# A DLRM tower on eight cores: right factors of layer 0 laid by DMA from the third chunk on, and layer 0 there in three rounded passes

## Chip, cores and metric

The kernel runs on all 8 cores of one Trainium2 chip, each with its own 128 samples. The time is the device time in microseconds of the slowest core, median over runs. Every core runs the same program, so the profile of the slowest stands for all.

## What is computed

```python
e = stack([tbl_f[ids[:, f]] for f in range(39)], axis=1)       # (1024, 39, 16)
def cin_layer(X0, Xi, W, b):                                   # W: (128, 39 * Fi)
    return einsum('hjk,bjd,bkd->bhd', W.reshape(128, 39, Fi), X0, Xi) + b[None, :, None]
x1 = cin_layer(e, e, W0, b0);  x2 = cin_layer(e, x1, W1, b1);  x3 = cin_layer(e, x2, W2, b2)
z = concatenate([x1.sum(2), x2.sum(2), x3.sum(2)], axis=1)
h = maximum(concatenate([z, dense_ctx], axis=1) @ W_top1 + b_top1, 0)
h = maximum(h @ W_top2 + b_top2, 0);  y = h @ W_top3
```

All in float32. The change is in layer 0, the first `cin_layer`, which needs all products e_j * e_k of a sample's 39 fields.

## The kernel before

A core has 128 samples x 16 dimensions = 2048 columns, cut into 16 groups of 128 and into five chunks (`CHUNKS`): group 0, groups 1 to 4, 5 to 8, 9 to 12, and 13 to 15. A chunk is 128, 512, 512, 512 and 384 columns wide. Engines are TensorE (PE), VectorE (DVE), ScalarE (ACT), GpSimd (POOL) and SyncE (SP), each with its own program; they meet at semaphores.

Layer 0 of a chunk (`q`): PE copies the fields three times over into 117 rows of PSUM with a selection matrix (`spread`, L838), and ACT keeps that as the left factors `l0_left` (L516). Seven more spreads (t = 0 to 6) bring the fields shifted by 3t, 3t+1 and 3t+2 as right factors; DVE multiplies left by right, straight out of PSUM, into `products[:, t]` (L692), and PE contracts each product with the weights `w0_sb` into `x1_ps` (`layer0`, L853), as one float32 matrix product that the profile shows as two records. ACT and DVE then keep `x1_ps` as a rounded part `x1_hi` and a rest `x1_lo` (fp32r, L542 and L702), and DVE sums it (L708).

Layer 1 of a group (`layer1`, L869): ten banks of 512 columns (the last 384), each three rounded passes, hi*hi, hi*lo and lo*hi, into a ring of six PSUM banks. A bank is read either by ACT (`scale_bank`, L549: four scalings by a field's value into `scaled`) or by DVE (four accumulations into `acc`, L752). ACT has banks 0, 2, 4, 6, 8 up to group 8 and 1, 3, 5, 7 from group 9 on; DVE has the rest. POOL adds ACT's banks in SBUF (L454), folds them with `acc` to `x2` (L468), and makes `diag`. PE contracts `x2` of group g with `diag` behind bank 0 of group g+2 (`contract`, L895), and ACT keeps the result (L563).

While layer 1 of one chunk runs, layer 0 of the next is made in its gaps. The order is written out by hand: `Plan` gives, by (group within the chunk, bank), behind which bank PE does a spread or a product of layer 0, and where DVE multiplies. DVE does an entry of a bank that is ACT's ahead of its own next bank, and the other way round. `LATER` serves chunks three to five:

```python
LATER = Plan({(0, 3): (0,), (0, 7): (1,), (1, 3): (2,), (1, 7): (3,), (2, 3): (4,), (2, 7): (5,), (3, 3): (6,), (3, 7): (LEFT,)},
             {(0, 3): (0,), (0, 7): (1,), (1, 3): (2,), (1, 7): (3,), (2, 3): (4,), (2, 7): (5,), (3, 3): (6,)},
             {(0, 6): (0,), (1, 0): (1,), (1, 6): (2,), (2, 0): (3,), (2, 6): (4,), (3, 0): (5,), (3, 6): (6,)},
             (3, 6), (3, 7), (3, 9))
```

All spreads of these chunks, the contractions and two `lay` steps (L843, the fields turned for ACT and DVE) share one PSUM bank, `g_ps`: each waits until its last user was read (`last(*which)`). SP's queue loads everything; its last long piece of work is `w2` in three pieces (L399), each behind the landing of one before.

Of the kernel before, what the change touches and what calls it, by code (L numbers as in the profile page):

```python
# [20 lines left out]
B, F, D, H = 1024, 39, 16, 128  # L21
# [58 lines left out]
NBANK = -(-F // JB)  # L80
# [48 lines left out]
class Plan:  # L129
    def __init__(self, spread, multiply, layer0, keep_x1_hi, keep_x1_lo, sum_x1):  # L130
        self.spread, self.multiply, self.layer0 = spread, multiply, layer0
        self.keep_x1_hi, self.keep_x1_lo, self.sum_x1 = {keep_x1_hi: (0,)}, {keep_x1_lo: (0,)}, {sum_x1: (0,)}


# [37 lines left out]
def spread_to(q, t=NT0 - 1):  # L172

    return (NT0 + 1) * q + t + 2

# [14 lines left out]
def build(nc, a, y_out):  # L190
# [9 lines left out]
    with ctx:  # L200
        def sb(name, shape, dt=fp32):
            return ctx.enter_context(nc.sbuf_tensor(name, shape, dt))
# [171 lines left out]
        def _(sp):  # L374
# [96 lines left out]
        def _(act):  # L471
# [142 lines left out]
        def _(dve):  # L614
# [160 lines left out]
        def _(pe):  # L775
# [311 lines left out]
```

## Time and profile before

| | us |
|---|---|
| median of 3 runs (lowest, highest) | 212.97 (212.9, 213.32) |
| the profiled execution | 213.65 |
| its span on the slowest core, 4 | 211.8 |
| spans of the cores | 205.8 to 211.8 |
| busy on core 4: PE / weight loads / DVE / ACT / POOL | 196.1 / 152.7 / 136.1 / 111.9 / 131.5 |

The span runs from the first to the last instruction of a core; the execution's own time has some 1.9 us around it. A matmul's row shows its duration with the pipeline's end, so neighbouring rows overlap: how much of PE a pass takes is the distance between starts. The same holds on DVE and ACT in part.

### The profile page before, as it was taken

To read this page: it belongs to the slowest core of one execution; us is meant where nothing else is said; L and a number is where in the kernel's file an instruction comes from. 1 tells how busy PE (TensorE), PEld (TensorE's weight loads), DVE (VectorE), ACT (ScalarE), POOL (GpSimd) and SP (SyncE) were. 2 spreads that over 40 slices of the span, in tenths; PEclk is the share of its full clock that TensorE was granted. 3 is DMA by queue.
4 is the path that set the end of the run, shared out by engine and by line. 5 is a ranking of instruction groups with operands and counts; after the bars stand their busy time and mean duration, and the time that the engine had idled before them with its cause. 6 is when DMAs were issued, how large, how long until landed. Compare 5 with 4: busy or idle time off the path is not lost.

```text
span 211.8 us, 3029 instructions; the slowest of 8 cores (205.8 to 211.8 us)
## 1 busy us (share of the span) xinstructions
PE 196.1 (93%) x892; PEld 152.7 (72%) x892; DVE 136.1 (64%) x438; ACT 111.9 (53%) x359; POOL 131.5 (62%) x145
## 2 busy tenths in 40 slices
PE   5960979999999999999999999999999999999995
PEld 4850869666567767777677777677777778887994
DVE  2579725546556747678575767987878899876001
ACT  3524442333665656787765668546264755784002
POOL 2777350124667877779897978876767489884000
PEclk9997575599999999999999999999999999999999
DMA  5889300854400000000000000000000000000000
GB/s 136 211 241 353 71 0 2 255 161 162 164 0 0 2 0 0 5 0 0 2 0 3 0 0 2 0 0 0 3 0 0 3 2 3 0 0 0 3 0 0
DMA packets 3414, 9.45 MB, mean 45 GB/s; under 512 B 1099, under 2 KB 1484, under 8 KB 3398
## 3 DMA queue, kind: packets, MB, share of 16 engines
q1 hardware_dynamic: 2774, 8.87, 13.8%
q0 software_dynamic: 480, 0.12, 0.9%
q10 hardware_dynamic: 144, 0.26, 0.4%
q8 instruction: 7, 0.11, 0.3%
q14 instruction: 9, 0.07, 0.1%
HBM read 9.25 MB, written 0.00 MB: 44 GB/s over the span
## 4 chain that ended last, share of the span: by engine, by line
PE 77%; POOL 7%; ACT 4%; issue 4%; DMA 3%; DVE 3%
PE y_ps L893 16%; PE y_ps L885 16%; PE y_ps L890 15%; PE x_ps L859 12%; POOL emb L415 7%; PE y_ps L998 4%; PE g_ps L841 4%; PE g_ps L902 4%; ACT scaled L556 3%; DMA emb<-in_tbl,ids_sb 2%; DMA ids_sb<-in_ids 2%; DVE acc L752 1%; PE y_ps L834 1%; DVE products L700 1%; PE y_ps L841 1%
## 5 line engine op out<-in xcount | busy, mean ns | idle before, releaser
L556 ACT ACTIVATE scaled<-y_ps,x_t 128x128 f32<-128x128 f32 x292 | 83.5, 369 | 58.2 <-PE y_ps L893 54.3
L752 DVE SCALAR_TENSOR_TENSOR acc<-y_ps,x_t,acc 128x128 f32<-128x128 f32 x300 | 84.5, 343 | 21.5 <-PE y_ps L893 20.3
L454 POOL TENSOR_TENSOR scaled<-scaled 128x512 f32<-128x512 f32 x57 | 73.4, 1288 | 39.3 <-ACT scaled L556 37.2
L885 PE MATMUL y_ps<-w_hi,x_hi 128*128 128x512 f32 (+1 forms) x160 | 73.6, 460 | 0.4 <-ACT x_hi L546 0.4
L893 PE MATMUL y_ps<-w_hi,x_lo 128*128 128x512 f32 (+1 forms) x160 | 63.1, 394 | 0.1
L890 PE MATMUL y_ps<-w_lo,x_hi 128*128 128x512 f32 (+1 forms) x160 | 62.7, 392 | 0.0
L885 PEld LDWEIGHTS y_ps<-w_hi,x_hi 128*128 128x128 f32 x160 | 30.6, 191 | 12.4 <-issue 3.5
L890 PEld LDWEIGHTS y_ps<-w_lo,x_hi 128*128 128x128 f32 x160 | 30.6, 191 | 10.7 <-issue 4.4
L893 PEld LDWEIGHTS y_ps<-w_hi,x_lo 128*128 128x128 f32 x160 | 30.4, 190 | 7.7 <-DVE x_lo L705 1.3
L859 PE MATMUL x_ps<-products,w_sb 117*128 117x512 f32 (+2 forms) x70 | 32.0, 555 | 0.0
L700 DVE TENSOR_TENSOR products<-l_left,g_ps 117x512 f32<-117x512 f32 (+2 forms) x28 | 17.3, 619 | 5.3 <-PE g_ps L841 5.3
L415 POOL DMA_INDIRECT emb<-in_tbl,ids_sb x15 | 14.8, 985 | 7.4 <-issue 4.3
L859 PEld LDWEIGHTS x_ps<-products,w_sb 117*128 117x128 f32 x70 | 14.4, 223 | 3.2
L841 PE MATMUL g_ps<-xs,sel 78*117 78x512 f32 (+2 forms) x33 | 15.4, 468 | 1.2 <-ACT g_sb L563 0.7
L446 POOL TENSOR_TENSOR diag<-x_t,consts 128x312 f32<-128x312 f32 x15 | 10.9, 728 | 7.0 <-ACT x_t L528 7.0
L747 DVE SCALAR_TENSOR_TENSOR acc<-y_ps,x_t,b_rows 128x128 f32<-128x128 f32 x16 | 5.6, 347 | 12.9 <-PE y_ps L893 12.3
L458 POOL TENSOR_TENSOR scaled<-scaled 128x256 f32<-128x256 f32 x16 | 11.8, 735 | 1.3
L464 POOL TENSOR_TENSOR scaled<-scaled,acc 128x256 f32<-128x256 f32 x15 | 11.1, 741 | 1.2
L780 PE MATMUL g_ps<-h 128*128 128x128 f32 x24 | 4.9, 393 | 7.4 <-DVE w_lo L668 7.4
L902 PE MATMUL g_ps<-diag,x 128*128 128x320 f32 x32 | 11.2, 432 | 0.0
L841 PEld LDWEIGHTS g_ps<-xs,sel 78*117 78x117 f32 x33 | 6.5, 196 | 5.6 <-ACT g_sb L563 2.4
L780 PEld LDWEIGHTS g_ps<-h 128*128 128x128 f32 x24 | 4.7, 303 | 7.6 <-DVE w_lo L668 7.6
(106 smaller groups left out, 159.4 us busy)
## 6 DMA issues: line engine op xcount, KB each, us to landing
w_sb<-in_w SPq DMA_DIRECT2D x3, 832.0 KB, 4.4
g_sb<-in_w SPq DMA_DIRECT2D x2, 768.0 KB, 9.6
wt_sb<-in_wt SPq DMA_DIRECT2D x1, 768.0 KB, 5.3
w_sb<-in_tables SPq DMA_DIRECT2D x1, 640.0 KB, 7.7
w_sb<-in_tables SPq DMA_DIRECT2D x1, 512.0 KB, 6.6
g_sb<-in_w SPq DMA_DIRECT2D x1, 512.0 KB, 9.2
wt_sb<-in_wt SPq DMA_DIRECT2D x1, 512.0 KB, 5.4
g_sb<-in_w SPq DMA_DIRECT2D x1, 448.0 KB
```

Of the source, the lines that this page charges most:

```text
L415: pool.indirect_dma_start(out=emb[:, n, :], out_offset=None, in_=a[f"tbl_{ORDER[n]}"], in_offset=bass.IndirectOffsetOnAxis(ap=ids_sb[:, n: ...
L454: nc.gpsimd.tensor_tensor(total, total, scaled[:, k, n, :], ALU.add).then_inc(pool_step, 1)
L458: nc.gpsimd.tensor_tensor(total[:, 0:2 * H], total[:, 0:2 * H], total[:, 2 * H:], ALU.add).then_inc(pool_step, 1)
L556: end = nc.scalar.activation(scaled[:, g % 2, i, m * H:(m + 1) * H], y_ps[:, (NBANK * g + n) % YRING, m * H:(m + 1) * H], ACT.Copy, scale= ...
L700: nc.vector.tensor_tensor(products[:, t, 0:w], l0_left[:, q % 2, 0:w], spread_bank(q, t)[0:P0, 0:w], ALU.mult).then_inc(products_made, 1)
L752: nc.vector.scalar_tensor_tensor(into, y, x, into, ALU.mult, ALU.add).then_inc(stepped, 1)
L841: mm(spread_bank(q, t)[0:P0, 0:w], sel[:, 1 + t, :], xs[:, at:at + w], start=True, stop=True).then_inc(spread_made, 1)
L859: mm(x1_ps[:, 0:WIDTH[q]], w0_sb[:, t, :], products[:, t, 0:WIDTH[q]], start=t == 0, stop=t == NT0 - 1).then_inc(products_used, 1)
L885: mm(out, hi, w1_hi[:, cols], start=True, stop=False)
L890: mm(out, hi, w1_lo[:, cols], start=False, stop=False)
L893: mm(out, lo, w1_hi[:, cols], start=False, stop=True).then_inc(y_made, 1)
L902: mm(g_ps[:, 0:FS * SB], x2[:, g % 2, :], diag[:, g % 2, :, :].rearrange("c j b -> c (j b)"), start=True, stop=True).then_inc(g_made, 1)
```

## The change

From the third chunk on (`LAID_FROM = 2`) PE does no spreads but that of the left factors. SP copies the right factors within SBUF: three DMAs for each t, of 39 rows each, from `l0_left` into `products[:, t]`, when the left factors are kept and the former product was used (63 DMAs in all). DVE multiplies in place. Each product is then split: ACT rounds it (`split_hi`), DVE subtracts (`split_lo`), into rings of three tiles, and PE makes three rounded passes with the weights split likewise once. The plan places the steps of product t at banks 1+5t (multiply, round), 3+5t (subtract) and 5+5t (layer 0), counted through the groups of the chunk.

```diff
+SPLIT_FROM = 2
+PRING = 3
+LAID_FROM = 2
+def at(m):
+    return divmod(m, NBANK)
-LATER = Plan({(0, 3): (0,), (0, 7): (1,), (1, 3): (2,), (1, 7): (3,), (2, 3): (4,), (2, 7): (5,), (3, 3): (6,), (3, 7): (LEFT,)},
-             {(0, 3): (0,), (0, 7): (1,), (1, 3): (2,), (1, 7): (3,), (2, 3): (4,), (2, 7): (5,), (3, 3): (6,)},
-             {(0, 6): (0,), (1, 0): (1,), (1, 6): (2,), (2, 0): (3,), (2, 6): (4,), (3, 0): (5,), (3, 6): (6,)},
-             (3, 6), (3, 7), (3, 9))
+STEP = 5
+LATER = Plan({at(15): (LEFT,)},
+             {at(1 + STEP * t): (t,) for t in range(NT0)},
+             {at(5 + STEP * t): (t,) for t in range(NT0)},
+             at(35), at(37), at(39),
+             {at(3 + STEP * t): (t,) for t in range(NT0)})
...
+            for q in range(LAID_FROM, Q):
+                sp.wait_ge(left_kept, q + 1)
+                for t in range(NT0):
+                    sp.wait_ge(products_used, NT0 * (q - 1) + t + 1)
+                    for i in range(ND):
+                        first = ND * t + i
+                        sp.dma_start(products[i * F:(i + 1) * F, t, 0:WIDTH[q]],
+                                     l0_left[first:first + F, q % 2, 0:WIDTH[q]]).then_inc(right_laid[t], 16)
             sp.wait_ge(out_kept, 1)
...
+            act.wait_ge(w0_folded, 1)
+            nc.scalar.activation(w0_hi[:, :, :], w0_sb[:, :, :], ACT.Copy).then_inc(w0_hi_made, 1)
+
+            def split_hi(q, t):
+                i = split_count(q, t)
+                act.wait_ge(products_made, NT0 * q + t + 1)
+                if i >= PRING:
+                    act.wait_ge(products_used, NT0 * SPLIT_FROM + i - PRING + 1)
+                w = WIDTH[q]
+                nc.scalar.activation(products_hi[:, i % PRING, 0:w], products[:, t, 0:w], ACT.Copy).then_inc(products_hi_made, 1)
...
             def multiply(q, t):
 
+                w = WIDTH[q]
+                if q >= LAID_FROM:
+                    dve.wait_ge(right_laid[t], 16 * ND * (q - LAID_FROM + 1))
+                    nc.vector.tensor_tensor(products[:, t, 0:w], l0_left[:, q % 2, 0:w], products[:, t, 0:w], ALU.mult).then_inc(products_made, 1)
+                    return
...
+            def split_lo(q, t):
+                i = split_count(q, t)
                 w = WIDTH[q]
+                dve.wait_ge(products_hi_made, i + 1)
+                nc.vector.tensor_tensor(products_lo[:, i % PRING, 0:w], products[:, t, 0:w], products_hi[:, i % PRING, 0:w].bitcast(fp32),
+                                        ALU.subtract).then_inc(products_lo_made, 1)
...
             for t in range(EARLY):
                 multiply(1, t)
+            dve.wait_ge(w0_hi_made, 1)
+            nc.vector.tensor_tensor(w0_lo[:, :, :], w0_sb[:, :, :], w0_hi[:, :, :].bitcast(fp32), ALU.subtract).then_inc(w0_lo_made, 1)
...
+                i = split_count(q, t)
+                hi, lo = products_hi[:, i % PRING, 0:WIDTH[q]], products_lo[:, i % PRING, 0:WIDTH[q]]
+                pe.wait_ge(products_hi_made, i + 1)
+                if i == 0:
+                    pe.wait_ge(w0_lo_made, 1)
+                mm(out, w0_hi[:, t, :], hi, start=first, stop=False)
+                mm(out, w0_lo[:, t, :], hi, start=False, stop=False)
+                pe.wait_ge(products_lo_made, i + 1)
+                mm(out, w0_hi[:, t, :], lo, start=False, stop=last).then_inc(products_used, 1)
```

The order on PE in group 6, from the product of layer 0 behind the contraction to bank 3; names are of tiles, out<-in; before:

```order
L859 MATMUL x_ps<-products,w_sb 128x512
L885 MATMUL y_ps<-w_hi,x_hi 128x512
L890 MATMUL y_ps<-w_lo,x_hi 128x512
L893 MATMUL y_ps<-w_hi,x_lo 128x512
L885 MATMUL y_ps<-w_hi,x_hi 128x512
L890 MATMUL y_ps<-w_lo,x_hi 128x512
L893 MATMUL y_ps<-w_hi,x_lo 128x512
L885 MATMUL y_ps<-w_hi,x_hi 128x512
L890 MATMUL y_ps<-w_lo,x_hi 128x512
L893 MATMUL y_ps<-w_hi,x_lo 128x512
L841 MATMUL g_ps<-xs,sel 117x512
```

and with the change:

```order
L934 MATMUL x_ps<-products_hi,w_hi 128x512
L935 MATMUL x_ps<-products_hi,w_lo 128x512
L937 MATMUL x_ps<-products_lo,w_hi 128x512
L963 MATMUL y_ps<-w_hi,x_hi 128x512
L968 MATMUL y_ps<-w_lo,x_hi 128x512
L971 MATMUL y_ps<-w_hi,x_lo 128x512
L963 MATMUL y_ps<-w_hi,x_hi 128x512
L968 MATMUL y_ps<-w_lo,x_hi 128x512
L971 MATMUL y_ps<-w_hi,x_lo 128x512
L963 MATMUL y_ps<-w_hi,x_hi 128x512
L968 MATMUL y_ps<-w_lo,x_hi 128x512
L971 MATMUL y_ps<-w_hi,x_lo 128x512
```

The product of layer 0 (L859) is three passes now (L934 to L937), and behind bank 3, the last three rows, no spread follows (L841 before) but bank 4.

The order on DVE over group 6; before:

```order
L747 SCALAR_TENSOR_TENSOR acc<-y_ps,x_t,b_rows 128x128
L749 TENSOR_SCALAR acc<-y_ps,x_t 128x128
L752 SCALAR_TENSOR_TENSOR acc<-y_ps,x_t,acc 128x128 x6
L700 TENSOR_TENSOR products<-l_left,g_ps 117x512
L752 SCALAR_TENSOR_TENSOR acc<-y_ps,x_t,acc 128x128 x8
L700 TENSOR_TENSOR products<-l_left,g_ps 117x512
L752 SCALAR_TENSOR_TENSOR acc<-y_ps,x_t,acc 128x128 x3
```

and with the change:

```order
L813 SCALAR_TENSOR_TENSOR acc<-y_ps,x_t,b_rows 128x128
L815 TENSOR_SCALAR acc<-y_ps,x_t 128x128
L818 SCALAR_TENSOR_TENSOR acc<-y_ps,x_t,acc 128x128 x2
L748 TENSOR_TENSOR products<-l_left,products 117x512
L818 SCALAR_TENSOR_TENSOR acc<-y_ps,x_t,acc 128x128 x4
L761 TENSOR_TENSOR products_lo<-products,products_hi 117x512
L818 SCALAR_TENSOR_TENSOR acc<-y_ps,x_t,acc 128x128 x4
L748 TENSOR_TENSOR products<-l_left,products 117x512
L818 SCALAR_TENSOR_TENSOR acc<-y_ps,x_t,acc 128x128 x4
L761 TENSOR_TENSOR products_lo<-products,products_hi 117x512
L818 SCALAR_TENSOR_TENSOR acc<-y_ps,x_t,acc 128x128 x3
```

Two multiplies (L700) stand behind banks 3 and 7 before. Now each multiply (L748) has one bank less in front of it, and a subtraction (L761) follows a bank later, each with both sources in SBUF.

## Rows read from the trace of the kernel before

**Rows 1.** The page: busy time of each engine (share of the span), number of instructions

```profile
PE 196.1 (93%) x892; PEld 152.7 (72%) x892; DVE 136.1 (64%) x438; ACT 111.9 (53%) x359; POOL 131.5 (62%) x145
```

**Rows 2.** Busy time by stretch: length, busy us (count) of PE, PEld, DVE, ACT, POOL

```profile
55.10:94.60 39.50, 38.92 (x160) 28.78 (x161) 26.35 (x86) 24.95 (x85) 30.40 (x32) 1.00 0.02 8
94.60:132.00 37.40, 37.40 (x151) 27.87 (x150) 26.10 (x86) 25.22 (x88) 30.91 (x32) 1.00 0.00 1
132.00:169.20 37.20, 36.50 (x150) 27.38 (x150) 30.11 (x100) 20.58 (x73) 25.99 (x28) 1.00 0.00 1
```

**Rows 3.** Timeline of PE, group 4: start us, duration us, engine, line, operation

```profile
91.55 1.02 PE L859 MATMUL x_ps<-products,w_sb 117*128 117x512 f32 x2
...
92.64 0.39 PE L890 MATMUL y_ps<-w_lo,x_hi 128*128 128x512 f32 x1
...
93.11 0.40 PE L841 MATMUL g_ps<-xs,sel 78*117 78x512 f32 x1
```

**Rows 4.** Timeline of PE, around layer 0 of the fifth chunk

```profile
147.76 0.81 PE L859 MATMUL x_ps<-products,w_sb 117*128 117x384 f32 x2
...
148.64 0.39 PE L890 MATMUL y_ps<-w_lo,x_hi 128*128 128x512 f32 x1
...
149.10 0.34 PE L841 MATMUL g_ps<-xs,sel 78*117 78x384 f32 x1
149.28 0.39 PE L885 MATMUL y_ps<-w_hi,x_hi 128*128 128x512 f32 x1
```

**Rows 5.** Timeline of PE, the spread behind bank 3 of group 11

```profile
154.25 0.39 PE L893 MATMUL y_ps<-w_hi,x_lo 128*128 128x512 f32 x1
154.81 0.43 PE L841 MATMUL g_ps<-xs,sel 78*117 78x384 f32 x1 [0.16 <-ACT g_sb L563]
```

**Rows 6.** Waits of PE's weight loads, 55.1 to 169.2 us: total, times, longest

```profile
PEld g_ps L850 <- DVE products L700: 1.3, 2, 0.7
```

**Rows 7.** Timeline of DVE, group 1

```profile
58.52 1.13 DVE L752 SCALAR_TENSOR_TENSOR acc<-y_ps,x_t,acc 128x128 f32<-128x128 f32 x4 [0.28 <-PE y_ps L893]
59.57 0.68 DVE L700 TENSOR_TENSOR products<-l_left,g_ps 117x512 f32<-117x512 f32 x1
60.16 1.12 DVE L752 SCALAR_TENSOR_TENSOR acc<-y_ps,x_t,acc 128x128 f32<-128x128 f32 x4
```

**Rows 8.** Timeline of PE, group 1

```profile
58.32 0.40 PE L841 MATMUL g_ps<-xs,sel 78*117 78x512 f32 x1
```

**Rows 9.** Groups by shape: a DVE subtraction of two SBUF tiles, count, busy, mean ns

```profile
L668 DVE TENSOR_TENSOR w_lo<-g_sb,w_hi 128x512 fp32r<-128x512 f32 x8 | 5.1, 691 | 0.0
```

**Rows 10.** Timeline of ACT, group 0

```profile
52.62 0.60 ACT L521 ACTIVATE l_left<-g_ps 117x512 f32<-117x512 f32 x1 [1.22 <-PE g_ps L841]
```

**Rows 11.** Busy by stretch, columns as in rows 2, then clock, DMA share, GB/s

```profile
56.00:57.00 1.00, 1.00 (x5) 0.82 (x6) 1.00 (x4) 0.59 (x3) 0.88 (x2) 1.00 0.06 16
```

**Rows 12.** Timeline of SP's queue

```profile
36.85 0.42 SPq L394 DMA_DIRECT2D dense_sb<-in_dense  x1
```

**Rows 13.** The page's DMA issues: size, median us from issue to landing

```profile
w_sb<-in_w SPq DMA_DIRECT2D x3, 832.0 KB, 4.4
```

**Rows 14.** Timeline of DVE and POOL, 19 to 22 us, in the start-up

```profile
19.56 0.55 DVE L672 TENSOR_TENSOR emb_x<-emb,emb_x 128x384 fp32r<-128x384 f32 x1
19.60 1.33 POOL L415 DMA_INDIRECT emb<-in_tbl,ids_sb  x1 [0.30 <-issue]
...
20.03 2.53 DVE L668 TENSOR_TENSOR w_lo<-g_sb,w_hi 128x512 fp32r<-128x512 f32 x4
21.23 0.95 POOL L415 DMA_INDIRECT emb<-in_tbl,ids_sb  x1 [0.30 <-issue]
```

**Rows 15.** Timeline of POOL, group 4's last add of a bank and its result

```profile
95.47 1.29 POOL L454 TENSOR_TENSOR scaled<-scaled 128x512 f32<-128x512 f32 x1 [1.17 <-ACT scaled L556]
...
98.47 0.46 POOL L468 TENSOR_TENSOR x<-scaled 128x128 f32<-128x128 f32 x1
```

**Rows 16.** Timeline of PE, the contraction of group 4

```profile
104.16 0.70 PE L902 MATMUL g_ps<-diag,x 128*128 128x320 f32 x2
```

More of the change, by code:

```diff
@@ L129, with __init__ @@
 class Plan:
-    def __init__(self, spread, multiply, layer0, keep_x1_hi, keep_x1_lo, sum_x1):
-        self.spread, self.multiply, self.layer0 = spread, multiply, layer0
+    def __init__(self, spread, multiply, layer0, keep_x1_hi, keep_x1_lo, sum_x1, split_lo=()):
+        self.spread, self.multiply, self.layer0, self.split_lo = spread, multiply, layer0, dict(split_lo)
         self.keep_x1_hi, self.keep_x1_lo, self.sum_x1 = {keep_x1_hi: (0,)}, {keep_x1_lo: (0,)}, {sum_x1: (0,)}
+def at(m):
+    return divmod(m, NBANK)
 EARLY = 2
@@ L172, in spread_to, with split_count @@
 def spread_to(q, t=NT0 - 1):
-    return (NT0 + 1) * q + t + 2
+    return (NT0 + 1) * min(q, LAID_FROM) + max(q - LAID_FROM, 0) + t + 2
+def split_count(q, t):
+    return NT0 * (q - SPLIT_FROM) + t
 CONTRACT_AT = 0
@@ L238, in build @@
         w0b_sb = sb("w0b_sb", [P0, NT0, H])
+        w0_hi = sb("w0_hi", [P0, NT0, H], fp32r)
+        w0_lo = sb("w0_lo", [P0, NT0, H], fp32r)
         w1_hi = sb("w1_hi", [H, F * H], fp32r)
@@ L252, in build @@
         products = sb("products", [P0, NT0, N])
+        products_hi = sb("products_hi", [P0, PRING, N], fp32r)
+        products_lo = sb("products_lo", [P0, PRING, N], fp32r)
         x1_hi = sb("x1_hi", [H, 2, N], fp32r)
@@ L335, in build @@
         w0_folded = sem("w0_folded")
+        w0_hi_made = sem("w0_hi_made")
+        w0_lo_made = sem("w0_lo_made")
         w1_hi_made = sem("w1_hi_made")
@@ L341, in build @@
         left_kept = sem("left_kept")
+        right_laid = [sem(f"right_laid{t}") for t in range(NT0)]
         products_made = sem("products_made")
         products_used = sem("products_used")
+        products_hi_made = sem("products_hi_made")
+        products_lo_made = sem("products_lo_made")
         x1_hi_made = sem("x1_hi_made")
@@ L573, in keep_due @@
                 if q is not None:
+                    if q >= SPLIT_FROM:
+                        for t in find(way.multiply, r, act_banks(g), n):
+                            split_hi(q, t)
                     if LEFT in find(way.spread, r, act_banks(g), n) and q + 1 < Q:
@@ L698, in multiply @@
                     dve.wait_ge(products_used, NT0 * (q - 1) + t + 1)
+                nc.vector.tensor_tensor(products[:, t, 0:w], l0_left[:, q % 2, 0:w], spread_bank(q, t)[0:P0, 0:w], ALU.mult).then_inc(products_made, 1)
+            def split_lo(q, t):
+                i = split_count(q, t)
                 w = WIDTH[q]
-                nc.vector.tensor_tensor(products[:, t, 0:w], l0_left[:, q % 2, 0:w], spread_bank(q, t)[0:P0, 0:w], ALU.mult).then_inc(products_made, 1)
+                dve.wait_ge(products_hi_made, i + 1)
+                nc.vector.tensor_tensor(products_lo[:, i % PRING, 0:w], products[:, t, 0:w], products_hi[:, i % PRING, 0:w].bitcast(fp32),
+                                        ALU.subtract).then_inc(products_lo_made, 1)
             def keep_x1_lo(q):
@@ L724, in multiply_due @@
                         multiply(q, t)
+                    for t in find(way.split_lo, r, dve_banks(g), n):
+                        split_lo(q, t)
                     if find(way.keep_x1_lo, r, dve_banks(g), n):
@@ L857, in layer0 @@
                     pe.wait_ge(x1_summed, q)
-                pe.wait_ge(products_made, NT0 * q + t + 1)
-                mm(x1_ps[:, 0:WIDTH[q]], w0_sb[:, t, :], products[:, t, 0:WIDTH[q]], start=t == 0, stop=t == NT0 - 1).then_inc(products_used, 1)
+                out, first, last = x1_ps[:, 0:WIDTH[q]], t == 0, t == NT0 - 1
+                if q < SPLIT_FROM:
+                    pe.wait_ge(products_made, NT0 * q + t + 1)
+                    mm(out, w0_sb[:, t, :], products[:, t, 0:WIDTH[q]], start=first, stop=last).then_inc(products_used, 1)
+                    return
+                i = split_count(q, t)
[7 more added lines that the diff above has]
+                mm(out, w0_hi[:, t, :], lo, start=False, stop=last).then_inc(products_used, 1)
             def wait_read(m):
```

## Prediction

> **What bounds the kernel now.** I read the page's busy times first, then busy time by stretch, then the timelines of TensorE (PE), VectorE (DVE), GpSimd (POOL) and SyncE (SP). PE is busy 93% of the span and no other engine over 64% [rows 1]. The change acts while groups 1 to 12 run. Cut where layer 1 of the second, third and fourth chunk begins (I call these the stretches; each makes layer 0 of the next chunk), they take 39.5, 37.4 and 37.2 us; PE is busy nearly throughout, at full clock, with DVE at 26 to 30 us and POOL at 26 to 31 [rows 2]. So PE's own work sets the pace, and what is taken from its queue counts at its issue spacing, not at the durations of the rows, which overlap.
>
> **What leaves PE.**
> - Spreads. A rounded pass of 512 columns starts 0.235 us after the one before (two in 0.47, from 92.64 to 93.11) [rows 3]; one of 384 takes 0.18 (149.10 to 149.28) [rows 4]. Seven spreads go from each of three chunks: 14 x 0.235 + 7 x 0.18 = 4.5 us.
> - Layer 0. An fp32 product occupies PE from 91.55 to the second pass of the next bank at 92.64, less that bank's first pass: 1.09 - 0.235 = 0.855 [rows 3]. Three rounded passes take 3 x 0.235 = 0.70, so 14 x 0.155 = 2.2. At 384 columns 0.88 - 0.235 = 0.645 becomes 3 x 0.18 = 0.54 [rows 4]: 7 x 0.105 = 0.7.
> - Stalls. In groups 9 to 12 the spread after bank 3 waits for ScalarE (ACT) to empty the shared bank `g_ps`: the pass at 154.25 ends its turn at 154.485 and the spread starts at 154.81, 0.33 us late, four times: 1.3 [rows 5]. Two lays waited for DVE's product in the same bank, 1.3 us of weight-load idle in all [rows 6], which lies partly under matmuls: I take half, 0.6. Without spreads the bank is free at both.
> Together 9.3 us.
>
> **What is added.** DVE multiplies as before, but with both sources in SBUF, and subtracts once more for each of 21 products; ACT rounds once for each. A DVE subtraction of 512 lasts 0.69 [rows 9], an ACT copy of 512, the nearest row to its rounding, 0.60 [rows 10]. DVE gains 14 x 0.6 + 7 x 0.5 = 12 us in 114, which it has room for: 30.1 + 7 x 0.5 = 33.6 of about 34 in the third stretch, the tightest, where the old multiplies' waits are no part of its busy time. ACT gains as much and is at 25 of 37 at most [rows 2]. The weights' rounding (896 elements, on ACT and DVE before group 1) I cost at nothing: it falls in the start-up, where both wait for PE; without that cover it would be about 1 us.
>
> The wait that takes the place of the old one is the third pass, which needs the low part. For an even product, in the first two stretches, count from the end of PE's issue of bank 1. A bank reaches DVE 0.2 us later (bank 3's issue ends at 58.32 [rows 8], DVE starts at 58.52 [rows 7]). Four accumulations take 1.05 (58.52 to 59.57) and a product 0.6 (59.57 to 60.16) [rows 7]. Bank 1, multiply, bank 3, subtract: 0.2 + 1.05 + 0.6 + 1.05 + 0.69 = 3.6. PE meanwhile issues banks 2 to 5 (2.82) and the two high passes (0.47): it arrives at 3.3. So 0.3 late, with the wake 0.4. ACT's rounding ends at 0.2 + 1.05 + 0.69 + 0.60 = 2.5, before the first pass at 2.8. Odd products have a contraction and banks 7 to 9 and 0 in front and arrive with 0.9 to spare. In the third stretch PE's pass arrives about 0.3 after an even low part and just with an odd one. Four even products in each of two stretches: 8 x 0.4 = 3.2 us back. The bounds: 0 (DVE happens to run ahead) and 21 x 0.4 = 8.4 (every product late).
>
> The transfers. Left factors of the third chunk are kept at 53.2 [rows 10]; the last piece of `w2`, ahead in the same queue, has landed soon after 56, as transfer activity drops to 6% there [rows 11]. SP spends 0.42 us on one issue [rows 12], so three for the first product are out by 54.5, and all 21 by 62. The `w2` pieces move 832 KB in 4.4 us [rows 13]; at that rate three transfers of 80 KB take 1.3, to 57.5. The first multiply is due near 58.2, where DVE was at work on the group's early banks. I take 0.2 us of delay; the bounds are 0 and 1.5. Later ones have a whole chunk's time.
>
> **A port rule against the trace.** All 42 new or changed DVE operations have two SBUF inputs, which until now DVE has only in the start-up and at the end, and POOL adds SBUF tiles all through these chunks. The one place where the two meet shows little: the indirect DMA issue at 19.60, beside such DVE operations, lasts 1.33 instead of 0.95, the next at 21.23 is not longer, and DVE's own four subtractions run through at 0.63 each [rows 14]. By these nearest rows DVE waits 0 and POOL gets up to 0.38 longer for each: 3.5 a group, 1.3 us. POOL has that slack: its result of group 4 is ready at 98.93 [rows 15] and is first read at 104.16 [rows 16], 5.2 us, of which it would use some 3. So I take 0; the other end, a DVE operation that waits out whatever POOL is doing, is the first rival.
> The Trainium skill (SBUF — State Buffer, "Who interferes with whom") states that "a DVE instruction with two SBUF inputs contends with a GpSimd instruction that reads SBUF", and describes the shared pair as an exclusive lock held for the whole instruction. By that rule the sum would be that of the first rival; the rows of the start-up agree with some contention and do not show the full wait.
>
> **Sum.** -9.3 + 3.2 + 0.2 = -5.9 us. The profiled execution took 213.65, so 207.7; its runs' median is 212.97, 0.7 lower, so **207.0**. With the bounds of the low parts and of the transfers: 203.6 to 213.5.
>
> **Rivals.**
> 1. DVE and POOL exclude each other: slower. POOL's operations last 1.29 (adds of 512) and 0.46 to 0.74 [rows 15], and it runs 30.9 of 37.4 us [rows 2]. An operation of DVE that arrives at random finds it busy 0.83 of the time, with sum(d^2) / (2 sum d) = (4 x 1.66 + 1.8) / (2 x 7.8) = 0.54 left: 0.45 us a wait. Both waits lie on the way to PE's third pass. The eight even products of the first two stretches pay 0.9 each, 7.2; in the third four even ones 0.6 and three odd ones 0.9, 5.1. Sum -5.9 + 12.3: **219.4**. It decides from a mean wait w where 8 x 2w + 4 x (2w - 0.3) + 3 x 2w = 5.9, w = 0.24 us; at half the full wait the change is worth nothing. For it: POOL is busy where the products fall. Against: DVE's undisturbed subtractions [rows 14], and PE's delay lets DVE and POOL catch up.
> 2. The low parts are late without any port: DVE and ACT block on each other in order (ACT's rounding stands ahead of the scaling of bank 2, which feeds POOL, and DVE's subtraction ahead of its next bank), so that most of the 21 third passes wait 0.4 to 0.5 instead of eight. 13 more x 0.45 = 5.9: **212.9**, no change. For it: DVE has only 0.4 us of room in 34 in the third stretch. Against: most products have 0.3 to 0.9 of slack by the count above.
> 3. The transfers are late: 63 small ones between partitions, each with its landing time (an ordinary load lands after 4.4 us [rows 13]). If the first set comes at 60 instead of 58, DVE and then PE lose up to 1.5 us once: **208.5**. Nothing recurs, as the next sets have a chunk's time. This one stays inside the forecast's own range.
> That the change does not do what it says I rule out: the order of instructions shows the spreads gone from PE and three passes in place of one.
>
> **Chances.** The forecast with rival 3 has 0.48, its own range 205 to 210. Rival 1 has 0.37, with results from 214 to 221. Rival 2 and weak forms of rival 1 have 0.15, from 210 to 214. A measurement of this kernel tells 0.2%, 0.4 us, from no change. Faster: 0.48 and half of the middle, 0.55. Same: 0.06. Slower: 0.37 and 0.02, 0.39. The range of 8 in 10 has to reach into rival 1: **205 to 219.5**.
>
> **What would show it.** Right: in the profile after, PE passes of layer 0 at 0.235 spacing with no `g_ps` spread; the three stretches of rows 2 at about 38.0, 36.3 and 33.9 us; eight stalls of about 0.4 before a third pass; POOL's adds still at 1.29 and DVE's products at 0.68. Wrong by rival 1: third passes waiting 1 us and more on DVE's subtraction, DVE or POOL operations that last over 1 us longer or start late beside each other, and stretches of 39 us or more. By rival 2: waits of 0.4 at nearly all products with unchanged durations. By rival 3: a DVE wait for a transfer near 58 us over 1 us long.

## The result and the profile after

| | before | after |
|---|---|---|
| median, us (lowest, highest) | 213.14 (212.9, 213.94), 4 runs | 216.76 (216.39, 218.72), 4 runs |
| ratio of the two | | 1.0137, interval 1.0079 to 1.0196 |
| profiled execution / span on core 0, us | | 216.49 / 214.7 |

The change makes the kernel slower: by 3.6 us between the medians, by 2.9 (1.7 to 4.2) by the ratio, which is taken over undisturbed executions alone and so is not the quotient of the medians. The forecast was 6 us faster; the time lies within the range given.

The page after, busy times and the granted clock of PE in 40 slices of 5.4 us:

```profile
PE 195.4 (91%) x892; PEld 154.3 (72%) x892; DVE 155.1 (72%) x460; ACT 119.8 (56%) x381; POOL 142.0 (66%) x145
PEclk9999585699976999999999999999999999999999
```

DVE has 19 us more work where 12 were reckoned, and POOL, whose instructions the change does not touch, 10.5 more [rows 1]. The clock dips in slices 12 and 13, 59 to 70 us.

The three stretches of core 0, columns as in [rows 2]:

```profile
54.56:97.81 43.25, 40.45 (x159) 30.70 (x160) 31.71 (x92) 27.39 (x92) 31.77 (x31) 0.92 0.33 96
97.81:136.19 38.38, 36.82 (x151) 27.38 (x151) 33.79 (x93) 27.76 (x95) 35.72 (x33) 1.00 0.12 35
136.19:172.07 35.88, 35.05 (x151) 27.05 (x150) 35.08 (x107) 23.01 (x80) 29.41 (x30) 1.00 0.01 3
```

43.3, 38.4 and 35.9 us against the 38.0, 36.3 and 33.9 expected. Two things are wrong: something that happens once in the first stretch, and something of 2 us in each.

**The one-time loss.** Around the first laid product on core 0; timeline of DVE, then of PE:

```profile
57.11 0.60 DVE L818 SCALAR_TENSOR_TENSOR acc<-y_ps,x_t,acc 128x128 f32<-128x128 f32 x2
59.70 0.69 DVE L748 TENSOR_TENSOR products<-l_left,products 117x512 f32<-117x512 f32 x1 [1.98 <-DMA products<-l_left]
```

```profile
58.97 0.40 PE L971 MATMUL y_ps<-w_hi,x_lo 128*128 128x512 f32 x1
61.31 0.47 PE L934 MATMUL x_ps<-products_hi,w_hi 117*128 117x512 f32 x1 [1.94 <-ACT products_hi L612]
```

DVE waits 1.98 us for the transfer, and PE stands idle as long. Why the transfer is late is in SP's queue, and core 3 shows the other case (timelines of ACT and SP on core 0, then of DVE on core 3):

```profile
52.09 0.60 ACT L558 ACTIVATE l_left<-g_ps 117x512 f32<-117x512 f32 x1 [1.22 <-PE g_ps L907]
```

```profile
53.89 0.33 SPq L426 DMA_DIRECT2D w_sb<-in_w  x1
54.31 3.25 SPq L435 DMA_DIRECT2D products<-l_left  x4
```

```profile
57.13 0.73 DVE L748 TENSOR_TENSOR products<-l_left,products 117x512 f32<-117x512 f32 x1 [0.28 <-DMA products<-l_left]
```

The left factors are kept at 52.69, but SP's program has the last piece of `w2` first, which itself waits for the landing of the piece before and goes out at 53.89. So the first laid transfer leaves at 54.31, 1.6 us after it could have. On cores 2, 4 and 7 it leaves 3.0, 2.6 and 1.7 us late, on 1, 3, 5 and 6 at most 0.5. DVE's waits follow: 2.0, 3.7, 3.5 and 2.1 us on cores 0, 2, 4 and 7, and 0.8, 0.3, 1.0 and 0.6 on 1, 3, 5 and 6. Without the time lost in the queue, 0.3 to 1.0 us would be left on every core. Two things can make up that rest, and no run separates them: the transfers are under way together with 832 KB, and SP needs 0.8 us for each of them (four in 3.25).

After the idle time the clock falls (busy time by window on core 0; the column ahead of the last two is the granted clock):

```profile
53.00:57.00 4.00, 3.53 (x14) 2.23 (x13) 2.46 (x7) 2.62 (x9) 2.76 (x3) 1.00 0.54 170
57.00:60.00 3.00, 2.36 (x11) 1.55 (x9) 1.02 (x4) 0.03 (x1) 1.15 (x2) 1.00 0.66 230
60.00:65.00 5.00, 3.69 (x12) 2.95 (x13) 3.98 (x11) 3.09 (x10) 2.70 (x2) 0.67 0.37 105
65.00:70.00 5.00, 5.00 (x17) 4.02 (x15) 2.63 (x8) 3.13 (x11) 1.94 (x3) 0.65 0.34 97
70.00:75.00 5.00, 4.91 (x21) 3.51 (x19) 3.39 (x10) 2.64 (x10) 3.81 (x5) 1.00 0.17 48
```

From 65 to 70 us PE is busy all the time but gets 17 matmuls done; on core 3, at full clock, it does 20 in 4.77 us of the same window. On core 0 neighbouring passes start 0.42 us apart there, against 0.235 [rows 3]:

```profile
65.02 0.63 PE L971 MATMUL y_ps<-w_hi,x_lo 128*128 128x512 f32 x1
65.44 0.63 PE L963 MATMUL y_ps<-w_hi,x_hi 128*128 128x512 f32 x1
```

**The recurring loss.** Groups by shape from 60 to 173 us; DVE, then POOL:

```profile
L748 DVE TENSOR_TENSOR products<-l_left,products 117x512 f32<-117x512 f32 x14 | 14.6, 1045 | 2.0 <-DMA products<-l_left 2.0
L761 DVE TENSOR_TENSOR products_lo<-products,products_hi 117x512 fp32r<-117x512 f32 x14 | 10.0, 712 | 0.0
L748 DVE TENSOR_TENSOR products<-l_left,products 117x384 f32<-117x384 f32 x7 | 6.7, 956 | 0.0
```

```profile
L491 POOL TENSOR_TENSOR scaled<-scaled 128x512 f32<-128x512 f32 x44 | 60.0, 1363 | 17.9 <-ACT scaled L593 13.7 <-POOL scaled L491 0.5
L483 POOL TENSOR_TENSOR diag<-x_t,consts 128x312 f32<-128x312 f32 x11 | 11.6, 1056 | 0.0
```

DVE's in-place product takes 1.05 us on average, 0.69 when POOL is idle (59.70 above). POOL's add is 1.36 instead of 1.29 [rows 15]. Two meetings in full, DVE and then POOL:

```profile
104.94 1.43 DVE L748 TENSOR_TENSOR products<-l_left,products 117x512 f32<-117x512 f32 x1
143.93 0.55 DVE L748 TENSOR_TENSOR products<-l_left,products 117x384 f32<-117x384 f32 x1
```

```profile
104.53 1.29 POOL L491 TENSOR_TENSOR scaled<-scaled 128x512 f32<-128x512 f32 x1
105.96 1.57 POOL L491 TENSOR_TENSOR scaled<-scaled 128x512 f32<-128x512 f32 x1
144.04 1.59 POOL L491 TENSOR_TENSOR scaled<-scaled 128x512 f32<-128x512 f32 x1
```

Whichever starts first keeps its own time, and the other waits until it is through. The add of 104.53 takes its 1.29 and ends at 105.82; the product that started under it ends at 106.37, 0.55 later. The next add starts under that product and ends 1.16 behind it, at 107.53. At 143.93 the product is first and takes its own time, and the add is longer by 0.3. The wait stands inside the later one's row, so neither engine shows idle time. It is the same in all such meetings: of the 224 products and subtractions of 512 columns on the eight cores, 175 start with more than 0.15 us of a POOL operation left, and every one ends 0.55 to 0.56 us behind that operation; the other 49 take 0.67 to 0.69.

PE pays at the third pass and, for ACT's rounding, at the first (waits, 55 to 173 us: total, times, longest):

```profile
PEld x_ps L934 <- ACT products_hi L612: 3.3, 8, 0.6
PEld x_ps L937 <- DVE products_lo L761: 7.4, 13, 0.7
PE x_ps L937 <- DVE products_lo L761: 2.5, 9, 0.3
```

**The measure used below.** The start-up differs between cores by some microseconds, in every kernel. So I read two intervals between starts in the timeline of PE: *lead*, from the first pass of group 1's layer 1 to the first contraction, and the *spacings* of the first twelve contractions, in three parts (three, four and four spacings; each makes layer 0 of one chunk). The rest, 24.92 us to the last contraction, is the same in every kernel. Spacings agree between cores within 0.6 us.

| kernel | median, us | ratio to before (interval) | lead, us | spacings, us |
|---|---|---|---|---|
| before | 213.14; 214.4 to 214.9 beside the runs below | 1 | 10.5 | 29.9 + 37.5 + 36.9 = 104.3 |
| after | 216.76 | 1.0137 (1.0079, 1.0196) | 14.9, 10.8, 16.0, 10.3, 16.0, 11.0, 10.6, 15.1 (cores 0 to 7) | 29.5 + 38.4 + 35.4 = 103.3 |
| k1_ahead | 213.4 | 0.9934 (0.9908, 0.9959) | 10.30, all cores | 29.5 + 38.4 + 35.4 = 103.2 |
| k2_ahead_thin | 207.71 | 0.9691 (0.9579, 0.9803) | 9.88 | 29.0 + 36.8 + 33.2 = 99.0 |
| k3_before_thin | 214.92 | 0.999 (0.995, 1.0029) | 10.52 | 104.3 |
| k4_ahead_shift | 209.92 | 0.9736 (0.9658, 0.9814) | 9.44 | 27.7 + 36.5 + 36.1 = 100.4 |
| k5_laid_only | 208.5 | 0.9728 (0.9686, 0.977) | 9.61 | 28.4 + 36.1 + 34.0 = 98.6 |
| k6_split_only | 213.48 | no interval; before 214.37 | 10.33 | 30.2 + 37.8 + 35.8 = 103.8 |
| k7_mixed | 209.69 | 0.9743 (0.9686, 0.98) | 9.44 | 27.7 + 36.5 + 35.8 = 100.1 |
| k8_warm | 217.78 | 1.0167 (1.012, 1.0213) | 15.6, 11.7, 17.7, 15.6, 12.2, 11.7, 11.7, 11.7 | 103.2 |
| k9_idle | 217.91 | 1.0107 (1.0009, 1.0205) | 14.9 to 15.2, all cores | 103.1 to 103.7 |
| k10_idle_warm | 215.23 | 1.0006 (0.9971, 1.0042) | 12.12, all cores | 103.2 |
| k11_third | 207.28 | 0.9635 (0.9592, 0.9679) | 9.44 | 27.7 + 36.1 + 34.0 = 97.9 |

### The profile page after: what moved, and what is told of

It is laid out like the page before. It is cut to its first block, busy times and chain, and to the rows that moved or that the text cites. A ratio compares the mean times of both kernels' runs of the same rounds, so it can differ in the third digit from the quotient of the medians.

```text
span 214.7 us, 3137 instructions; the slowest of 8 cores (209.2 to 214.7 us)
## 1 busy us (share of the span) xinstructions
PE 195.4 (91%) x892; PEld 154.3 (72%) x892; DVE 155.1 (72%) x460; ACT 119.8 (56%) x381; POOL 142.0 (66%) x145
## 4 chain that ended last, share of the span: by engine, by line
PE 61%; DVE 22%; DMA 11%; issue 3%; ACT 2%; SPq 2%; ACTq 0%; DVEq 0%
PE y_ps L971 11%; PE y_ps L963 11%; PE y_ps L968 11%; DVE acc L818 6%; DVE products L748 5%; DMA w_sb<-in_w 5%; PE y_ps L1076 4%; PE x_ps L937 4%; PE g_ps L980 3%; DVE emb L692 3%; DVE products_lo L761 3%; DMA wt_sb<-in_wt 3%; PE g_ps L846 2%; PE y_ps L883 2%; DMA ids_sb<-in_ids 2%
## 5 line engine op out<-in xcount | busy, mean ns | idle before, releaser
L491 POOL TENSOR_TENSOR scaled<-scaled 128x512 f32<-128x512 f32 x57 | 76.7, 1345 | 32.0 <-ACT scaled L593 26.9
L963 PE MATMUL y_ps<-w_hi,x_hi 128*128 128x512 f32 (+1 forms) x160 | 66.6, 416 | 0.4 <-ACT x_hi L583 0.4
L612 ACT ACTIVATE products_hi<-products 117x512 fp32r<-117x512 f32 (+1 forms) x21 | 12.6, 601 | 27.3 <-DVE products L748 27.3
L748 DVE TENSOR_TENSOR products<-l_left,products 117x512 f32<-117x512 f32 (+1 forms) x21 | 21.3, 1015 | 2.0 <-DMA products<-l_left 2.0
L483 POOL TENSOR_TENSOR diag<-x_t,consts 128x312 f32<-128x312 f32 x15 | 14.5, 968 | 7.1 <-ACT x_t L565 7.1
L761 DVE TENSOR_TENSOR products_lo<-products,products_hi 117x512 fp32r<-117x512 f32 (+1 forms) x21 | 14.3, 682 | 0.0
L501 POOL TENSOR_TENSOR scaled<-scaled,acc 128x256 f32<-128x256 f32 x15 | 13.3, 889 | 1.2
L495 POOL TENSOR_TENSOR scaled<-scaled 128x256 f32<-128x256 f32 x16 | 12.1, 754 | 1.3
L934 PE MATMUL x_ps<-products_hi,w_hi 117*128 117x512 f32 (+1 forms) x21 | 10.4, 497 | 2.2 <-ACT products_hi L612 2.1
L937 PE MATMUL x_ps<-products_lo,w_hi 117*128 117x512 f32 (+1 forms) x21 | 9.6, 458 | 2.5 <-DVE products_lo L761 2.5
L927 PE MATMUL x_ps<-products,w_sb 117*128 117x128 f32 (+1 forms) x28 | 11.3, 527 | 0.0
## 6 DMA issues: line engine op xcount, KB each, us to landing
g_sb<-in_w SPq DMA_DIRECT2D x2, 768.0 KB, 10.5
g_sb<-in_w SPq DMA_DIRECT2D x1, 512.0 KB, 10.3
```

Of the source, the lines that this page charges most:

```text
L483: nc.gpsimd.tensor_tensor(diag[:, k, 0:F, :], x0_t[:, g, :].unsqueeze(2).broadcast_to([128, F, SB]), mask.unsqueeze(1).broadcast_to([128, ...
L491: nc.gpsimd.tensor_tensor(total, total, scaled[:, k, n, :], ALU.add).then_inc(pool_step, 1)
L761: nc.vector.tensor_tensor(products_lo[:, i % PRING, 0:w], products[:, t, 0:w], products_hi[:, i % PRING, 0:w].bitcast(fp32), ALU.subtract) ...
L937: mm(out, w0_hi[:, t, :], lo, start=False, stop=last).then_inc(products_used, 1)
L963: mm(out, hi, w1_hi[:, cols], start=True, stop=False)
```

## The experiments

Theory A: one half of the loss is the late first transfer, with the clock that falls after it; the other half is DVE and POOL making each other wait. Its rivals are named with each run.

**k1_ahead**: the third chunk's laid transfers go ahead of `w2`'s second and third piece.

```diff
-            for k in range(W2_PIECES):
+            load_w2(0)
...
             for q in range(LAID_FROM, Q):
                 sp.wait_ge(left_kept, q + 1)
...
+                if q == LAID_FROM:
+                    load_w2(1)
+                    load_w2(2)
```

> The change, with the third chunk's 21 x 3 transfers put ahead of the second and third piece of w2 in SP's queue. Theory A (the first product waits for transfers that stand behind w2, PE idles 2 to 4 us on the slower cores and its granted clock falls for some 7 us): the idle of DVE before its first in-place product (2.0 us on core 0, 3.7 on core 2 of the change) falls to under 0.5 on all cores, the granted clock stays at 1.00 from 45 us on, and the time falls by 5 to 7 us against the change, to 210 to 212. Rival (the transfers are slow by themselves, whatever stands ahead): the idle stays at 1 us or more and the clock still falls on some cores, 215 to 217. Both: the spacings of the contractions from the third on stay as in the change (103.3 us from that of group 0 to that of group 11).

The lead is 10.30 on all eight cores, and the clock is 1.00 from 53 to 75 us. The spacings do not move: 103.2. The wait and the fall of the clock are gone together, and the recurring loss stays. The time falls less than was expected, to 213.4 instead of 210 to 212: between the two ratios to the kernel before, 4.3 us.

**k2_ahead_thin** and **k3_before_thin**: k1_ahead, and the kernel before, with POOL's adds and folds on 8 columns instead of 512 and 256. (The other columns of these sums are left out.)

```diff
-                    nc.gpsimd.tensor_tensor(total, total, scaled[:, k, n, :], ALU.add)
+                    nc.gpsimd.tensor_tensor(total[:, 0:8], total[:, 0:8], scaled[:, k, n, 0:8], ALU.add)
```

> The same, with POOL's adds, folds and the add of acc cut to 8 of their 512 or 256 columns (so the sums of ACT's banks are left out but for 8 columns; the diag products and the last add of two halves stay). Theory B (DVE's operations with two SBUF inputs and POOL's adds lengthen each other): DVE's in-place product of 512 falls from a mean of 1.05 to 0.68 us, that of 384 from 0.96 to 0.55, and the contractions' 103.3 us fall to 99 to 101, as the delay before the third pass falls from 0.45 to under 0.35. Rival C (only the order of steps is late, no port): durations and spacings as in the run above, within 0.5 us.

> Control: the kernel before, with the same cut of POOL's adds (the sums of ACT's banks left out but for 8 columns). Both theories: no change of the contractions' spacing beyond 0.5 us (104.3 in all), DVE's products at 0.68 and 0.55, 212 to 213.5 us. If it falls as much as the run above does, POOL's adds hold PE by their own lateness and not through a port.

With POOL light, k1_ahead becomes shorter by 4.2 us of spacings and 0.4 of lead, the kernel before by nothing. So POOL's load costs time only in the changed kernel, where DVE reads two SBUF tiles. DVE's product and subtraction are at their own time again (groups by shape, k2_ahead_thin):

```profile
L764 DVE TENSOR_TENSOR products_lo<-products,products_hi 117x512 fp32r<-117x512 f32 x13 | 8.9, 682 | 0.0
L751 DVE TENSOR_TENSOR products<-l_left,products 117x512 f32<-117x512 f32 x12 | 8.2, 682 | 0.0
```

What is left before third passes is eight delays of some 0.33 us.

**k4_ahead_shift**: k1_ahead with layer 0 one bank later, so that the low part has more time.

```diff
-             {at(5 + STEP * t): (t,) for t in range(NT0)},
-             at(35), at(37), at(39),
+             {at(6 + STEP * t): (t,) for t in range(NT0)},
+             at(37), at(38), at(39),
```

> The first of these kernels, with layer 0 one bank later (6 + 5t; x1 kept at banks 37 and 38 of the chunk). Theory C (the third pass comes too early for its low part, whatever lengthens DVE): 11 delays of 0.22 to 0.49 us before a third pass go, and those before the first pass too, together 4 to 5 us less than the first kernel, 206 to 208. Rival B (DVE itself is the bound, as its lengthened operations fill it): the delays move to PE's waits for DVE's banks and it gains under 1.5 us.

The first two parts gain 1.7 and 1.8 us and the lead 0.9; the last loses 0.7. This version beats the kernel before by 2.6% (1.9 to 3.4), at 209.9 instead of the 206 to 208 hoped for. DVE and POOL still make each other wait (the product of 512 columns at 0.99). In the first two parts PE no longer pays for that at the third pass: one of fourteen is late, by 0.2 us. Three contractions, those of groups 5, 6 and 8, are late by 0.6 to 0.8 us instead (core 0); the profile does not show what they wait for.

**k5_laid_only** and **k6_split_only**: the two halves of the change, one at a time.

On k1_ahead, for k5_laid_only:

```diff
-SPLIT_FROM = 2
+SPLIT_FROM = 5
```

and on the changed kernel, for k6_split_only, with the spreads, products and lays placed by the new table (subtraction two banks, layer 0 four banks behind each spread):

```diff
-LAID_FROM = 2
+LAID_FROM = 5
+SPREADS = (3, 7, 13, 17, 23, 27, 33)
```

> k1_ahead with the right factors laid by DMA in chunks 3 to 5 as there, but layer 0 as one fp32 matmul in every chunk: no rounded copy, no subtract, no third pass. Theory A (VectorE and GpSimd lengthen each other where both work in SBUF, and the third pass passes that on to TensorE): one product operation on VectorE at 0.9 to 1.1 us with 40% of the exposure gone, and no third pass to hold up. The sum of the eleven spacings of the contraction loses the spreads (4.5 us) and most of the banks' stalls of before, gets nothing from layer 0: 98.5 to 100.5 us against 103.2 in k1_ahead and 104.3 before; time ratio to before 0.965 to 0.98. Theory B (the gain of the change lies in layer 0's rounded passes): layer 0 at 1.77 instead of 1.19 us, 23 times, gives 2.9 us more than k1_ahead needs and nothing back: 105 to 106 us, ratio 1.00 to 1.01.

> The other half alone: right factors spread by TensorE in every chunk as before (banks 3, 7, 13, 17, 23, 27, 33), and layer 0 in three rounded passes from the third chunk on, with the subtract two banks and layer 0 four banks behind the multiply. Nothing is laid, so no transfer is waited for and w2 comes as before: start of layer 1's second group to first contraction 10.3 to 10.8 on all cores. The multiply reads its right factor from PSUM: 0.69 us as before if it is the SBUF operand pair that GpSimd lengthens (theory A), the subtract at 0.68 to 0.8. TensorE gains at most 2.9 us in layer 0 and pays the third pass's waits: theory A expects a sum of spacings of 102.5 to 105 (ratio 0.985 to 1.005); theory B (the passes carry the gain) 99 to 101, ratio 0.97 or lower.

Laying alone gives 5.7 us of spacings and 0.9 of lead: 2.7% faster, though DVE's in-place product still takes 0.86 us. It is one operation, and nothing hangs closely on it. The split passes alone give 0.7 us of their 2.9. So it is not contention alone: the three passes, which need a rounding and a subtraction between the product and PE, earn little with laid factors or without. k6_split_only also shows which operand matters. DVE, then POOL:

```profile
105.38 0.68 DVE L756 TENSOR_TENSOR products<-l_left,g_ps 117x512 f32<-117x512 f32 x1
```

```profile
105.07 0.73 POOL L484 TENSOR_TENSOR diag<-x_t,consts 128x312 f32<-128x312 f32 x1
105.76 1.31 POOL L492 TENSOR_TENSOR scaled<-scaled 128x512 f32<-128x512 f32 x1
```

The product that reads PSUM runs beside two operations of POOL, and none of the three is longer than alone. Where the other 2.2 us of layer 0's gain went in this kernel I have only in part: seven third passes 0.11 us late, four first passes 0.8 us in all at chunk ends, one contraction 0.56. These are 2.1 us in all, but the kernel before has small delays of its own, so how much of the 2.2 they explain is open.

**k7_mixed**: k4_ahead_shift, with the unshifted plan for the last chunk.

```diff
+LAST = Plan({}, LATER.multiply, {at(5 + STEP * t): (t,) for t in range(NT0)}, at(35), at(37), at(39), LATER.split_lo)
```

> k4_ahead_shift for chunks 3 and 4 and the unshifted places for the last chunk. If the three stretches are independent, as the sums of k1_ahead (29.5, 38.4, 35.4) and k4_ahead_shift (27.7, 36.5, 36.1) suggest, it gives 27.7, 36.5, 35.4 = 99.6 us against 100.4: time ratio to before 0.967 to 0.975, some 0.7 us under k4_ahead_shift. If the shift in one chunk only pushes the delay into the next, the last stretch stays at 36.1 or above and the ratio at 0.974 or above.

The last part came out at 35.8, between the two: 0.3 us of the 0.7 hoped for, and the times of the two kernels cannot be told apart. Most of the last part's loss comes with it from the chunk before or lies in DVE's load there (35.08 of 35.88 us busy in the third stretch of the changed kernel); which, this run does not tell.

**k8_warm**: the changed kernel with ten matmuls where PE stood idle.

```diff
+                if i == 0:
+                    warm(10, x1_ps)
```

> The changed kernel, with ten matmuls of 128 columns (on zeros' place, in the bank that layer 0 fills next) on TensorE ahead of the first rounded pass, where it idled 1.9 us on core 0. The wait of VectorE for the first laid factor stays (2 to 3.7 us on cores 0, 2, 4, 7). Theory A (wait and clock both): the clock no longer falls between 53 and 75 us (mean 0.95 or more instead of 0.84 on these cores), and second group of layer 1 to first contraction takes 11.5 to 14 us there instead of 14.9 to 16.0; time ratio to before 1.00 to 1.01. Rival (the wait alone is the price, the clock falls for another reason): the clock falls as before and the interval stays at 15 to 16 or rises by the dummies' time; ratio 1.014 or more.

A miss of design. The ten took 2.39 us and the wait was longer (timeline of PE, core 0):

```profile
55.76 2.39 PE L846 MATMUL x_ps<-h 128*128 128x128 f32 x20
59.70 0.50 PE L936 MATMUL x_ps<-products_hi,w_hi 117*128 117x512 f32 x1 [1.55 <-ACT products_hi L612]
```

PE still idled 1.55 us, and the clock fell again (0.67 from 60 to 65); the same on cores 2 and 3. Core 4 shows what was meant: DVE waits 2.17 us there, the ten matmuls cover it, the clock is 1.00 from 53 to 75 us and the lead 12.2, where the changed kernel with a wait of 2.1 on core 7 has 15.1. As the wait differs from run to run and from core to core, the next two make the idle time by hand.

**k9_idle** and **k10_idle_warm**: k1_ahead, where no transfer is late, with three idle products on DVE ahead of the first laid one; the second also with twelve matmuls on PE to cover them.

```diff
+                    if q == LAID_FROM and t == 0:
+                        for k in range(3):
+                            nc.vector.tensor_tensor(filler[:, k, 0:w], l0_left[:, q % 2, 0:w], products[:, t, 0:w], ALU.mult)
+                if i == 0:
+                    warm(12, x1_ps)
```

> k1_ahead (no wait for transfers on any core) with three more products on VectorE, into a tile of their own that nobody reads, ahead of the first laid product: some 2.1 to 3.3 us (0.69 to 1.1 us each) for which TensorE stands idle on every core, with nothing late in the DMA queues. Theory A (the idle itself lets the clock fall, as on cores 0, 2, 4, 7 of the changed kernel): granted clock well under 1.00 in the 8 us after the first product on most cores, and second group of layer 1 to first contraction 10.3 + 2.5 to 3.3 + 1.5 to 3 for the clock = 14.3 to 16.5 us; time ratio to k1_ahead 1.02 to 1.03. Rival (the clock fell there with the late transfers, not with the idle): clock stays at 1.00, 12.5 to 13.5 us, ratio 1.01 to 1.015.

> k9_idle with twelve fp32 matmuls of 128 columns (0.24 us each, so 2.9 us) on TensorE where it would stand idle. Theory A: the clock stays at 1.00 and only the length of the extra products is paid: second group to first contraction 12.5 to 13.7 us, 1.5 to 3 us less than k9_idle, and the time as much less. Rival: nothing changes against k9_idle, or it is longer.

Core 3, windows of 60 to 65 and 65 to 70 us, k9_idle and then k10_idle_warm:

```profile
60.00:65.00 5.00, 3.56 (x12) 2.90 (x13) 4.11 (x11) 3.09 (x10) 2.57 (x2) 0.69 0.37 105
65.00:70.00 5.00, 5.00 (x17) 4.01 (x16) 2.63 (x8) 2.97 (x10) 1.94 (x3) 0.63 0.33 97
```

```profile
60.00:65.00 5.00, 5.00 (x35) 4.49 (x35) 4.16 (x12) 3.99 (x14) 2.71 (x2) 1.00 0.37 105
65.00:70.00 5.00, 5.00 (x24) 4.08 (x23) 4.28 (x13) 3.20 (x11) 4.32 (x5) 1.00 0.34 100
```

The delay on DVE is the same in both. With PE idle (2.08 us at the first product) the lead is 14.9 to 15.2 on all cores; with PE kept at work it is 12.12. So the wait costs 12.1 - 10.3 = 1.8 us and the clock another 2.8 to 3.1. k9_idle reproduces the lead of the changed kernel's cores 0 and 7 without any late transfer: so the clock falls with the idle time, not with the transfers. The times follow: 217.91 and 215.23.

**k11_third**: split products in the third chunk alone (with k4_ahead_shift's places), one float32 product in the fourth and fifth.

```diff
+SPLIT_TO = 3
-                    if q >= SPLIT_FROM:
+                    if SPLIT_FROM <= q < SPLIT_TO:
```

> k1_ahead with split products in the third chunk alone (layer 0 there one bank later, as in k4_ahead_shift) and one fp32 matmul in the fourth and fifth, as in k5_laid_only. If VectorE's slack is what decides whether the three passes pay, the stretches are 27.7 (k4_ahead_shift), 36.1 and 34.0 (k5_laid_only) = 97.9 us against 98.6, and 9.44 us ahead of them against 9.61: time ratio to before 0.967 to 0.972, 0.5 to 0.9 us under k5_laid_only. Rival (k5_laid_only already is at TensorE's own time, and the later layer 0 pushes its delay into the fourth chunk): 98.6 or more, ratio 0.973 or more.

97.9 us in parts of 27.7, 36.1 and 34.0, and a lead of 9.44, each as put down beforehand; the ratio, 0.9635, is a little under the 0.967 to 0.972 expected. It is the fastest version here, 3.65% under the kernel before.

## Why the prediction was wrong

**What PE loses: right.** The spreads and stalls were 4.5 + 1.3 + 0.6 = 6.4 us; k5_laid_only, which has just these, gives 5.7 + 0.9 = 6.6. Layer 0's 2.2 at 512 columns is 1.1 for one chunk; k11_third against k5_laid_only has 0.7 + 0.2 = 0.9.

**The third pass: right without POOL.** Eight stalls of 0.4, 3.2 us, were counted; k2_ahead_thin has eight of 0.33, and its whole change against before is (99.0 + 9.9) - (104.3 + 10.5) = -5.9, where the forecast's terms of PE and of the third pass give -9.3 + 3.2 = -6.1.

**The port term failed: taken as 0, it is 4.6 us.** k1_ahead minus k2_ahead_thin is 4.2 in spacings and 0.4 in lead. The step that failed is the reading of [rows 14]: DVE's four subtractions of the start-up ran beside one indirect transfer's issue, which took 0.38 longer, and that was taken for the case in hand. It was the nearest row, but POOL was issuing there, not adding SBUF tiles. The argument that POOL has slack was true and beside the point, since it is DVE's wait that reaches PE. Rival 1 had the mechanism: DVE does wait out the POOL operation that it meets. Its price, 12.3, was too high, and 4.6 is 0.37 of it. It took DVE's operations to arrive at random and to wait 0.45 us each. The average product of 512 columns waits 0.36 on core 0, the average subtraction 0.03, as it starts where POOL's operation has 0.2 us or less left. Nor is the third pass the only place that pays. From k2_ahead_thin to k1_ahead on core 0 the starts of third passes are later by 1.9 us in all, those of first passes by 2.0; the forecast gave the rounding 0.3 us of room there, and a late product uses it up.
The Trainium skill (SBUF — State Buffer, "Who interferes with whom") has DVE with two SBUF inputs contend with a GpSimd instruction that reads SBUF, and describes the pair of ports that they share as an exclusive lock, held for a whole instruction. Here the trace agrees with both: all 175 operations that start under one of POOL's end 0.55 to 0.56 us behind it, and k6_split_only's product from PSUM stays at 0.68 us beside the same work of POOL.

**The transfers failed: taken as 0.2, bounds 0 and 1.5; they cost up to 5.7 us.** Two steps. First, the start. The queue was taken as free when the left factors are kept, from the slowest core alone (kept at 53.2, last piece of `w2` out at 52.2). The trace of the kernel before has it the other way round on five cores; ACT and SP of core 0:

```profile
48.85 0.60 ACT L521 ACTIVATE l_left<-g_ps 117x512 f32<-117x512 f32 x1 [1.22 <-PE g_ps L841]
```

```profile
52.42 0.33 SPq L399 DMA_DIRECT2D w_sb<-in_w  x1
```

There the first laid transfer can leave no earlier than 52.8, over 3 us after its source is ready. That every core runs the same program does not make the slowest stand for all: the cores differ by some microseconds in their start-up, and this term hangs on that. Besides, SP spends 0.8 us on each laid transfer where one issue of 0.42 was the model [rows 12]. Half of the cores wait 2.0 to 3.7 us. Secondly, and more: a wait of PE was priced at its length. Rival 3 said "lose up to 1.5 us once": it had the late transfers and the wait near 58 us, but for another reason (a landing time for each) and at too low a price. Each wait of 1.9 us and more carries 2.3 to 3.0 us of clock with it (the lead above k1_ahead's, less the longer wait of PE). On cores 1 and 5, where PE waits 0.8 and 1.0, the clock stays at 1.00.

**The sum again.** -5.9 as k2_ahead_thin has it and +4.6 for the two engines together is -1.3; k1_ahead measures 0.9934, -1.4 us. The lead of cores 0, 2, 4 and 7 is 4.6 to 5.7 above k1_ahead's, which makes such a core slower than before by 3.3 to 4.4. The slowest cores of the two profiled executions, 211.8 and 214.7 us, differ by 2.9: 4.4 more lead, 1.0 less in the spacings, and a start-up that happened to be 0.5 shorter. That the time lies where rival 1 had its results, 214 to 221, is luck: contention alone, in k1_ahead, leaves the kernel faster than before.

**Rival 2** (low parts late without any port) did not come: with POOL light only eight third passes wait. Its remedy, layer 0 one bank later, is nevertheless right, as k4_ahead_shift shows.

## What to carry to other kernels

Where an operation of VectorE comes to read two SBUF tiles, price it as waiting for the end of whatever GpSimd operation on SBUF it meets, by the places of both in the plan, and not by the nearest row of another kind; then ask whether the consumer stands close behind it. A wait of PE near 2 us costs more than its length, here 1.8 us of waiting and some 3 of clock, so put small transfers that PE's chain needs ahead of long loads in a queue, and look at all cores. Test the halves of a change apart: here laying the factors gives nearly all the gain, and splitting pays only in the one chunk where VectorE has room.

## What the hardware showed beside

- After some 2 us without a matmul in the middle of full work, the granted clock went from 2.4 to 1.2 GHz for part of the next 8 to 10 us (0.67 and 0.65 as means of 5 us), though PE was busy again at once, and came back by itself. Twelve small matmuls in the gap, 2.8 us, kept it at 2.4. Waits of 0.8 and 1.0 us (cores 1 and 5 of the changed kernel) did not lower it.
- A VectorE operation with both operands in SBUF and a GpSimd operation in SBUF exclude each other: the later one waits for the end of the first, and the wait stands inside its row, not as idle time before it. So the product goes from 0.69 to 1.05 us on average and 1.43 at most, GpSimd's `diag` from 0.73 to 1.06, its fold (L501) from 0.74 to 0.94. The subtraction goes only from 0.68 to 0.71 on core 0, by its place in the plan: it starts with 0.2 us or less of GpSimd's operation left.
- A transfer of 78 KB from SBUF to SBUF, 39 rows, takes SP's queue 0.8 us to put out, twice the 0.42 of a plain load [rows 12]; the third chunk's 21 went out in 16 to 18 us.
